# A graph layer with weighed order statistics: the weighed slots added on TensorE, three classes summed on ScalarE, GpSimd left with the products

**Trace summary.** One profiled execution on the slowest core, in us unless ns is written; L12 is line 12 of the kernel. 1 busy time (PEld: TensorE's weight loads), 2 busy tenths in 40 slices (PEclk: granted clock), 3 DMA queues, 4 the chain that ended last, 5 costly groups with the idle time before them and its releaser, 6 DMA issues.

```text
span 187.9 us, 4746 instructions; the slowest of 8 cores (184.0 to 187.9 us)
## 1 busy us (share of the span) xinstructions
PE 135.7 (72%) x1683; PEld 102.9 (55%) x1683; DVE 164.4 (87%) x849; ACT 78.5 (42%) x183; POOL 80.3 (43%) x100
## 2 busy tenths in 40 slices
PE   3498999767988799976918999859368490668240
PEld 1245664434976688976915557646257370646130
DVE  4545989899799999999999999999999999999720
ACT  1217878998299184942200338512241201132010
POOL 6200000082008999600000007998899607267813
PEclk9999999999999999999996999999755867585555
DMA  7799000000000000000000000000100000000000
GB/s 143 235 318 271 15 0 0 3 0 0 0 7 0 3 2 3 0 5 3 3 2 3 0 2 3 0 0 19 30 14 3 0 0 3 0 2 7 28 10 21
DMA packets 3339, 5.46 MB, mean 29 GB/s; under 512 B 1904, under 2 KB 2032, under 8 KB 3312
## 3 DMA queue, kind: packets, MB, share of 16 engines
q1 hardware_dynamic: 2208, 2.49, 5.1%
q10 hardware_dynamic: 592, 2.10, 3.6%
q0 software_dynamic: 512, 0.53, 1.1%
HBM read 4.85 MB, written 0.26 MB: 27 GB/s over the span
## 4 chain that ended last, share of the span: by engine, by line
DVE 60%; PE 18%; issue 7%; POOL 6%; ACT 3%; DMA 3%; POOLq 0%; DVEq 0%; ACTq 0%
DVE early L781 19%; DVE adj_in L753 16%; DVE early L814 8%; DVE found L809 7%; PE pair L961 5%; PE pair L958 4%; POOL out L477 4%; DVE key L622 3%; DMA adj_in<-in_adj 3%; PE pair L1008 2%; PE pair L1118 2%; DVE edge_t L753 2%; PE pair L936 2%; POOL early L448 1%; ACT apart L1271 1%
## 5 line engine op out<-in xcount | busy, mean ns | idle before, releaser
L1118 PE MATMUL pair<-adj_in,feat_hi 128*64 128x360 f16 (+11 forms) x208 | 31.4, 326 | 17.5 <-DVE adj_in L753 17.5
L781 DVE TENSOR_TENSOR early<-early 128x120 f32<-128x120 f32 (+12 forms) x130 | 39.5, 363 | 0.8
L1023 PE MATMUL pair<-perm,key 128*128 128x240 f16 (+3 forms) x256 | 27.7, 266 | 5.0 <-ACT key_t L1313 2.8
L1118 PE MATMUL pair<-adj_in,feat_lo 128*64 128x360 f16 (+11 forms) x208 | 31.2, 323 | 0.0
L753 DVE TENSOR_SCALAR adj_in<-key_t 128x80 f16<-128x80 f16 (+8 forms) x147 | 31.1, 295 | 0.0
L448 POOL TENSOR_TENSOR early<-early,coef 128x120 f32<-128x120 f32 (+10 forms) x17 | 10.3, 635 | 46.4 <-DVEq L785 39.4
L1023 PEld LDWEIGHTS pair<-perm,key 128*128 128x128 f16 x256 | 22.8, 103 | 8.5 <-issue 7.2
L1118 PEld LDWEIGHTS pair<-adj_in,feat_hi 128*64 128x64 f16 x208 | 14.6, 122 | 21.6 <-DVE adj_in L753 10.2
L814 DVE MATCH_REPLACE8 early<-found,early 128x31 f32<-128x31 f32 (+7 forms) x115 | 21.2, 194 | 0.0
L1337 ACT COPY early<-pair 128x480 f32<-128x480 f32 (+14 forms) x19 | 8.8, 463 | 28.4 <-PE pair L1118 28.4
L809 DVE MAX8 found<-early 128x8 f32<-128x31 f32 (+8 forms) x163 | 19.4, 189 | 0.3
(11 more groups left out here) (157 smaller groups left out, 295.5 us busy)
## 6 DMA issues: line engine op xcount, KB each, us to landing
adj_in<-in_adj SPq DMA_DIRECT2D x4, 512.0 KB, 8.9
adj_in<-in_adj ACTq DMA_DIRECT2D x4, 512.0 KB, 14.1
x_in<-in_x SPq DMA_DIRECT2D x1, 256.0 KB, 17.3
x_in<-in_x,node_at POOLq DMA_INDIRECT x8
out<-centred,node_at POOLq DMA_INDIRECT x8
w<-in_L_gnn_W SPq DMA_DIRECT2D x3, 32.0 KB, 9.1
bias<-in_L_gnn_b SPq DMA_DIRECT2D x1, 32.0 KB, 7.8
mask_u<-in_nodemask ACTq DMA_DIRECT2D x1, 1.0 KB
```

What stands on the lines that cost most here:

```text
L781: step.did(dve.tensor_tensor(slots_of(side(k, to), c.cols, piece, by), slots_of(side(k, a), c.cols, piece), slots_of(side(k, b), c.cols, p ...
L1023: last = pe.matmul(sorted_ps[n % 2][:, 0:2 * (b - a)].rearrange("p (h j) -> p h j", h=2), key[:, t, m * P:(m + 1) * P], perm[:, t, :].rear ...
L1118: last = pe.matmul(gather_ps[i % 2][h * C:(h + 1) * C, own_cols:n], part[:, t, :], source[:, t, h, :], start=t == 0 and part is feat_hi an ...
```

**Starting point.**

| what | value |
|---|---|
| time, median of 3 runs | 189.13 us (188.99 to 190.1) |
| the profiled execution's own time | 189.63 us, span of its slowest core 187.9 us |
| busy over the span | VectorE 87%, TensorE 72%, GpSimd 43%, ScalarE 42% |
| chain that ended last, share of VectorE | 60% |
| GpSimd at the 12-slot class, and at the residual | 137.56 to 145.82 us, and 145.97 to 148.93 us |
| GpSimd at the 8-slot class | 155.80 to 160.78 us |
| GpSimd at the 6-slot and 4-slot classes | 165.49 to 170.84 us |
| VectorE: last MAX8 class summed | 179.1 us |
| last store issued on GpSimd | 183.96 to 184.91 us |

**Computes.**

```python
# x (8, 1024, 64), adj (8, 1024, 1024), per graph:
h = relu(layernorm(x))
adj_d = adj with every skip-th neighbour of a node dropped (both ways), self kept
s = sort over the neighbours of a node of h, in each of the 64 features; nv = number of neighbours
agg = 0
for tau, w in zip((0.25, 0.5, 0.75), (0.25, 0.5, 0.25)):
    pos = tau * max(nv - 1, 0); lo, hi, frac = floor(pos), ceil(pos), pos - floor(pos)
    agg += w * (s[lo] + frac * (s[hi] - s[lo]))
out = x + (relu((h + agg) @ W1 + b1) @ W2 + b2) * mask
```

**Change tried.**

- For the classes 9 to 13 GpSimd keeps the products and gives up the additions. TensorE adds the slots: one float32 matmul with an identity matrix for each weighed slot, accumulated in PSUM, and ScalarE copies the sum to SBUF.
- For the classes 8, 7 and 6 VectorE gives up the products and sums. GpSimd multiplies them, and ScalarE sums each column by an ACTIVATE (Relu, the values are not negative) that accumulates: 36 of them.
- On VectorE the MAX8 rounds of the large classes are placed anew, so that 2, 2, 3, 3 and 1 rounds lie after the one-hots of the 16-slot class and the networks of the 16-, 12-, 8- and 6-slot classes; 3 are left after the last network (before: 4, 3, 2, 1, 0 and 4). Two comparisons of counts and `rooms` come earlier.
- The gathers of x by GpSimd wait for the one-hots of the 12-slot class, and then go beside the network of the 16-slot class; they had followed the sums of that class.
- In the MLP the parts that take `own` go ahead of those that take `agg`, one ScalarE activation serves both halves of a block, and in the last block only the columns of the MAX8 classes wait for VectorE's last sums.

```diff
@@ -47,7 +47,7 @@
 MEETS_IN = (3, 0, 1, 3, 0, 1, 0, 1)
-LARGE_UNTIL = (4, 7, 9, 10, 11, 12, 13)
+LARGE_UNTIL = (2, 4, 7, 10, 11, 12, 13)
...
@@ -211,7 +211,8 @@
 BLOCKS = (1, 2, 3, 0)
-SUMS_FOR = (3, 4, 5, 5)
+TOP8_END = KLASS[BY_TOP8 - 1].end
+WEIGHED_ON_POOL = (8, 7, 6, 9, 10, 11, 12, 13)
...
@@ -234,9 +235,10 @@
          *coefficients(8), *rows(1, 5, 6), *coefficients(7), *rows(1, 6, 7), *coefficients(6), *rows(1, 7), ("nodes", 0), ("counts", 1),
-         *rows(2), ("counts", 2), *mixed(gathers(*LARGE, 9), coefficients(*LARGE)), *mixed(gathers(10), coefficients(9)),
-         *mixed(rows(3), coefficients(10)), ("counts", 3), *gathers(11), *rows(4), ("counts", 4), *mixed(gathers(12), coefficients(11)),
-         *gathers(13), *coefficients(12, 13)]
+         *rows(2), ("counts", 2), *mixed(gathers(*LARGE, 9), coefficients(*LARGE)), ("reduce", 8), *mixed(gathers(10), coefficients(9)),
+         *mixed(rows(3), coefficients(10)), ("counts", 3), ("reduce", 7), *gathers(11), ("reduce", 6), *rows(4), ("counts", 4), ("add", 9),
+         *mixed(gathers(12), coefficients(11)), ("add", 10), *coefficients(12), ("add", 11), *gathers(13), *coefficients(13),
+         ("first", 0), ("own parts", 1), ("second", 0), ("add", 12), ("add", 13)]
...
@@ -439,23 +450,20 @@
 
-            def sum_class(n):
-                k = NETWORKS[n]
+            def weigh_class(k):
+
                 c = KLASS[k]
                 pool.wait_ge(coef_copied, LAST_COEF[k] + 1)
+                if c.top8:
+                    pool.tensor_tensor(top_of(k), top_of(k), coef[:, COEF_AT[k]:COEF_AT[k] + c.weighed * c.cols], ALU.mult)\
+                        .then_inc(weighed, 1)
+                    return
                 for i in range(2):
                     for piece in pieces([s for s, at in enumerate(c.side[0:c.weighed]) if at == i]):
                         steps.did(pool.tensor_tensor(slots_of(side(k, c.most), c.cols, piece), slots_of(side(k, i), c.cols, piece),
-                                                            slots_of(coef[:, COEF_AT[k]:COEF_AT[k] + c.weighed * c.cols], c.cols, piece), ALU.mult))
-
-                weighed, left_slots = side(k, c.most), c.weighed
-                while left_slots > 1:
-                    steps.wait()
-                    half, left_slots = left_slots // 2, left_slots - left_slots // 2
-                    to = weighed[:, 0:half * c.cols] if left_slots > 1 else agg[:, c.first:c.end]
-                    steps.did(pool.tensor_tensor(to, weighed[:, 0:half * c.cols],
-                                                 weighed[:, left_slots * c.cols:(left_slots + half) * c.cols], ALU.add))
-
+                                                     slots_of(coef[:, COEF_AT[k]:COEF_AT[k] + c.weighed * c.cols], c.cols, piece), ALU.mult))
+                steps.wait()
+                pool.engine_nop().then_inc(weighed, 1)
...
@@ -479,6 +487,7 @@
                 pool.wait_ge(nodes_known, 2)
+                pool.wait_ge(onehot_made, DVE_CHUNKS.index(LAST_CHUNK[10]) + 1)
...
@@ -489,15 +498,21 @@
 
-            for n, ready in enumerate((1, 2, 3, 5, 5)):
-                pool.wait_ge(class_sorted, ready)
-                sum_class(n)
-                steps.wait()
-                pool.engine_nop().then_inc(classes_summed, 1)
-                if n == 0:
-                    gather_x()
-                if n == 1:
-                    residual()
+            pool.wait_ge(tops_made, 1)
+            for k in (8, 7, 6):
+                weigh_class(k)
+            gather_x()
+            pool.wait_ge(class_sorted, 1)
+            weigh_class(9)
+            pool.wait_ge(class_sorted, 2)
+            weigh_class(10)
+            residual()
+            pool.wait_ge(class_sorted, 3)
+            weigh_class(11)
+            pool.wait_ge(class_sorted, 4)
+            weigh_class(12)
+            pool.wait_ge(class_sorted, 5)
+            weigh_class(13)
...
@@ -836,20 +847,14 @@
 
-            def weigh_all(classes):
-                done = {(k, KLASS[k].cols - 1): step.n for k in classes}
-                for since in range(2):
-                    for k in classes:
-                        weigh(k, since, done)
-
-            def finish(piece, ready=y_made, done=out_made):
+            def finish(piece, ready=y_made, done=out_made, made_ps=y_ps):
                 for i in (2 * piece, 2 * piece + 1):
                     h, b = MLP_BLOCKS[i]
                     at = h * 4 + b
                     dve.wait_ge(ready, 2 * piece + 2)
                     if not i:
                         dve.wait_ge(rest_made, 1)
-                    dve.scalar_tensor_tensor(out=y[:, at, :], in0=y_ps(i), scalar=mask_at[:, at:at + 1], in1=rest[:, at, :],
+                    dve.scalar_tensor_tensor(out=y[:, at, :], in0=made_ps(i), scalar=mask_at[:, at:at + 1], in1=rest[:, at, :],
...
@@ -888,10 +893,12 @@
             wide_one_hots(range(len(POOL_CHUNKS)))
-            weigh_all([8, 7, 6])
             make_one_hots(LAST_CHUNK[5], MOST_SLOTS)
             make_one_hots(LAST_CHUNK[9], MOST_SLOTS)
             counts_hot(1)
+            counts_hot(2)
+            step.wait()
+            dve.engine_nop().then_inc(tops_made, 1)
...
@@ -900,21 +907,20 @@
             top8(large, LARGE_UNTIL[2])
-            counts_hot(2)
             sort(11, LAST_CHUNK[12])
             make_one_hots(LAST_CHUNK[12], MOST_SLOTS)
             top8(large, LARGE_UNTIL[3])
             counts_hot(3)
+            counts_hot(4)
             sort(12, LAST_CHUNK[13])
             make_one_hots(LAST_CHUNK[13], MOST_SLOTS)
-            counts_hot(4)
-            sort(13, 0)
             top8(large, LARGE_UNTIL[4])
             rooms()
+            sort(13, 0)
+            top8(large, LARGE_UNTIL[5])
             finish(0)
-            top8(large, LARGE_UNTIL[5])
+            top8(large, LARGE_UNTIL[6])
             finish(1)
-            top8(large, LARGE_UNTIL[6])
...
@@ -1141,12 +1147,41 @@
 
-            def to_hidden(piece, values, start):
-
-                cols = slice(BLOCKS[piece] * P, (BLOCKS[piece] + 1) * P)
+            def add(k):
+
+                c = KLASS[k]
+                pe.wait_ge(ident_widened, 1)
+                pe.wait_ge(sorted_copied, len(RANGES) * TILES)
+                pe.wait_ge(weighed, WEIGHED_ON_POOL.index(k) + 1)
+                if NETWORKS.index(k):
+                    pe.wait_ge(agg_copied, NETWORKS.index(k))
+                for n in range(c.weighed):
+                    last = pe.matmul(agg_ps[:, c.first:c.end], ident_f[:, :], side(k, c.most)[:, n * c.cols:(n + 1) * c.cols],
+                                     start=n == 0, stop=n == c.weighed - 1)
+                last.then_inc(added, 1)
+
+            def own_part(piece):
+
+                if piece == 0:
+                    pe.wait_ge(weights_loaded, 16 * 5)
+                    pe.wait_ge(own_placed, len(OWN_FIRST))
+                if piece == 1:
+                    pe.wait_ge(gather_copied, len(CHUNKS))
+                    pe.wait_ge(coef_copied, len(COEFS))
+                    pe.wait_ge(counts_copied, len(RANGES))
+                if piece == 3:
+                    pe.wait_ge(relu_made, 2)
                 for h in range(2):
-                    last = pe.matmul(hidden_ps(2 * piece + h), w1[h * C:(h + 1) * C, :], values[h * C:(h + 1) * C, cols],
-                                     start=start, stop=False, skip_group_check=True)
+                    pe.matmul(hidden_ps(piece)[:, h, :], w1[h * C:(h + 1) * C, :], own[h * C:(h + 1) * C, BLOCKS[piece] * P:(BLOCKS[piece] + 1) * P],
+                              start=True, stop=False, skip_group_check=True)
+
+            def agg_part(piece, first=0, end=P):
+
+                at = BLOCKS[piece] * P
+                pe.wait_ge(agg_copied, (3, 4, 5, 2)[piece])
+                for h in range(2):
+                    last = pe.matmul(hidden_ps(piece)[:, h, first:end], w1[h * C:(h + 1) * C, :], agg[h * C:(h + 1) * C, at + first:at + end],
+                                     start=False, stop=False, skip_group_check=True)
...
@@ -1156,27 +1191,24 @@
 
-            def mlp_second(i, ready=relu_made, done=y_made):
+            def mlp_second(i, ready=relu_made, done=y_made, made_ps=y_ps):
                 pe.wait_ge(ready, i + 1)
-                pe.matmul(y_ps(i), hidden[:, i % 4, :], w2[:, :], start=True, stop=True).then_inc(done, 1)
+                pe.matmul(made_ps(i), hidden[:, i % 4, :], w2[:, :], start=True, stop=True).then_inc(done, 1)
 
             pe.wait_ge(dve_consts, 1)
             warm_up()
-            def mlp(piece):
-                pe.wait_ge(weights_loaded, 16 * 5)
-                pe.wait_ge(gather_copied, len(CHUNKS))
-                pe.wait_ge(coef_copied, len(COEFS))
+            def second_layer(piece):
+
                 if piece >= 2:
-                    pe.wait_ge(relu_made, 2 * piece - 2)
-                to_hidden(piece, own, start=True)
```

(112 more changed lines are left out.)

**Effect.** Change in run time: -4.1%.

The changed kernel took 182.31 us (median of 4 runs, 180.85 to 182.53) against 189.59 us beside it (188.99 to 190.1): ratio 0.959, 95% interval 0.952 to 0.967. The forecast was 181.7 us, within 178.5 to 186.

A forecast was written before the change was run, and what follows sets the result against it. The prediction took VectorE to bound the kernel where the change acts: 189.1 - 1.9 (products and sums) - 6.5 (GpSimd's slowing of VectorE) + 1 (a delayed gather's copy) = 181.7 us, within 178.5 to 186.

The forecast's parts named there:

- VectorE bounds the kernel: From 84 to 179 us, what leaves VectorE's queue or runs faster there comes off the end nearly one for one.
- The chain of waits: From 84 us to 179 us it runs almost wholly on VectorE, with a single wait of 5 us for a gather.
- The main cause: At the 12-slot and 8-slot classes, half of 13.3 us of GpSimd overlap with networks and one-hots returns, some 6.5 us.
- the products beside MAX8: GpSimd's products run beside VectorE's MAX8, which loses nothing; with the additions gone, some 6.5 us comes back.
- The residual of x: 2.9 us of work on GpSimd, which still meets VectorE's network of the 8-slot class.
- Products and sums of the classes 8, 7 and 6: These leave VectorE's queue, which takes 1.9 us off the time.
- The delays that were added: 36 accumulating activations, 0.25 us each, 9 us of ScalarE; those outside class 8 may delay a gather's copy by 1 us.
- the way to the other side: Additions waiting for GpSimd's products hold gathers; 8-, 6- and 4-slot networks each wait 4 us: 192 us; slower by over 1% 0.04.
- The 1 us feared for the small MLP blocks: Three small blocks pass GpSimd, TensorE and ScalarE beside two rounds and may hold VectorE for 1 us; not counted.
- The tail: Behind the last network one round fewer lies, but small MLP blocks may hold VectorE; counted as nothing.

**Why the prediction was right, and where a step missed.**

The forecast was 181.7 us and the kernel took 182.31 us, 7.3 us less than before (ratio 0.959, 0.952 to 0.967).

**VectorE bounds the kernel.** Right. Of a mean span that fell from 185.75 to 178.06 us, 7.9 us came off the stretch between VectorE's first wide one-hot and its last sum (98.95 to 91.04 us). Before that stretch 0.4 us were gained, after it 0.6 us were lost. The chain of waits that the forecast cites does not show this to the end: in the kernel before it passes at 165.5 us to GpSimd's sums of the 6-slot and 4-slot classes and its stores. But VectorE's last sum comes at 179.1 us, and the last block of the MLP, which needs it, is done 3.5 us later on that core. The granted clock of TensorE, mean over the span, was higher too (0.90 to 0.94 for 0.87); VectorE's idle time in its stretch went from 1.26 to 0.88 us, so anything that it waits for can account for 0.4 us of the gain.

**The main cause: GpSimd's elementwise work no longer meets VectorE's one-hots and networks.** Right, and shown. The forecast put it at 6.5 us. In the two traces the same one-hots, network operations and comparisons on VectorE take 5.9 us less (67.4 to 61.5 us), and MAX8 the same (22.4 us). Measured against the time that the same forms take while GpSimd is idle, those that overlap its elementwise work took 8.7 us longer before and 2.8 us longer after; for the others it is 2.0 us in both. With GpSimd's additions alone put back, the kernel took 185.42 us, and VectorE's stretch grew by 3.6 us. Three additions that nothing needs, put beside a network, made the kernel 183.86 us; put beside MAX8, 181.14 us. With the MAX8 rounds alone put back into their old places, VectorE's stretch grew by 2.3 us on cores 0 to 3, in one-hots and comparisons and not in the rounds. In the profile the sign of it is one form with two durations: two one-hots of 2048 columns take 2.37 us while GpSimd computes and 1.28 us while it doesn't.

This is what the Trainium skill states in "SBUF — State Buffer", section "Who interferes with whom": VectorE and GpSimd share one pair of SBUF ports; a VectorE instruction with two SBUF inputs contends with a GpSimd instruction that reads SBUF, one in a two-port performance mode contends with GpSimd, and one with a single input outside these modes does not. The traces agree in which operations lose: network operations (two inputs) and float16 one-hots lose, MAX8 (one input, 0.73 us for four either way) doesn't. That the one-hots, which have one input, run in such a mode, and which port is held, was not measured here.

**The step that missed: "the products beside MAX8".** Only the product of the 12-slot class ran there on every core. That of the 16-slot class waited for the eight gathers of x, which the change had put ahead of it, and met the next network on all eight cores: 1.2 us lost on VectorE, where it lost nothing before. On four of the cores the last gather took 10.5 us; on the slowest core the product took 3.87 us, where it took 1.70 us before. That of the 8-slot class waited for its coefficients. On cores 0 to 4 they came in time; on cores 5 to 7, three of the four cores on which ScalarE had stood still earlier (last section), it ran from 148.1 us or later, when MAX8's three rounds were over, and VectorE lost 0.5 us to it on the mean of all cores. With the gathers of x alone put behind the 16-slot product again, VectorE's stretch was 0.8 us shorter on cores 0 to 3.

**The residual of x.** The forecast let it meet the network of the 8-slot class as before. Its first half ran beside MAX8 instead, and what VectorE lost to the residual fell from 2.1 to 1.1 us. The 12-slot and 8-slot classes had cost VectorE 3.8 and 2.7 us, the 6.5 us of the forecast. So this term was sized right for what it counted, and the 5.9 us measured are, within rounding, 6.5 us less 1.2 and 0.5 us for the two products, plus 1.1 us for the residual and 0.1 us for the smallest classes.

**Products and sums of the classes 8, 7 and 6.** The forecast took off the 1.9 us that they took. VectorE's products and sums together fell by 1.6 us in the trace. With these three classes alone back on VectorE the kernel was only 0.9 us slower (183.23 us): 2.0 us of work came back, but 1.5 us went off networks and comparisons, because in that kernel the gathers of x started 2.3 us earlier against VectorE's own work. They did so as well in two kernels that left the three classes on GpSimd, so that run does not price this part alone.

**The delays that were added.** The forecast allowed 1 us for gathers' copies held up by ScalarE's sums. None shows: VectorE's idle time fell, and a sum took 0.20 us, not 0.25. Nor did the way to the other side that the forecast named come about, additions on TensorE that wait for GpSimd and hold the gathers until each network waits 4 us: the longest wait of VectorE in its stretch was 1.0 us, on one core. The 1 us feared for the small MLP blocks beside the last rounds didn't come either. So the sum missed in both directions, and that it came within 0.6 us of the measured time is in part luck.

**The tail.** Counted as nothing, and nearly so: the last block of the MLP and the last stores took 3.2 and 5.3 us before, 3.5 and 5.6 us after. In the profiled execution of the changed kernel cores 5 and 6 had 1.1 to 1.5 us more than the others in each of the two, and core 5 was the slowest; why, was not settled.

**What stays open.** The additions, the three classes and the rounds, each put back alone, and the place of the gathers come to 3.6 + 0.9 + 2.3 - 0.8 = 6.0 us of the 7.9 us (the last two on cores 0 to 3). That the rest is how they act together (with the old rounds, additions on GpSimd would meet networks that they miss now) is an argument and not shown: no kernel with all undone but one was run, and the earlier comparisons and the new order of the MLP were not undone. Also open is why the first gather of x starts 3.3 to 3.6 us after VectorE begins the 16-slot network in the changed kernel, and 1.1 us after it in three kernels close to it. A changed kernel with that earlier start should gain some 1 us more, an estimate from the 1.2 us at the 16-slot product, which falls to 0.2 us or less in those three.

**What to carry to other kernels.**

When two engines are both busy and one is the bound, compare the duration of one and the same form where the other engine works and where it is idle: the share that is lost (here about half), times the overlap, is what moving the other's work is worth, and it need not touch the bounding engine's list of operations. Place what must stay on GpSimd beside VectorE's operations that don't slow (here MAX8 and MATCH_REPLACE8), and check for each such piece, on every core, that its other inputs are there in time, or it slides into the next stretch. Work ahead of it in the same queue (here eight gathers, 10 to 20 us) counts as such an input. And before a run with one part undone is taken as the price of that part, look whether anything else moved with it (here the start of the gathers).

**What the runs showed of the hardware that was not expected.**

- A single indirect DMA of GpSimd takes 0.94 to 1.43 us beside float32 networks or MAX8, and 9.71 to 10.94 us when it is issued 0.5 to 1.5 us before VectorE makes float16 one-hots between network steps: it ends 1.6 to 1.8 us after the last of these one-hots. On four of the eight cores of the changed kernel the last gather of x slipped into this (10.5 us), on the others it was issued in time and took 0.94 us. The Trainium skill's "SBUF — State Buffer", section "SBUF: two separate sides", says that the descriptors of such a DMA are written by GpSimd, which is locked out while VectorE runs a two-port operation; the trace agrees with the lockout, though VectorE ran network operations between the one-hots, and the gather didn't pass then.
- An elementwise operation of GpSimd can be held in the same way: with the gathers behind the product, the first half of the residual took 7.94 us on core 0, beside one-hots, and 1.04 us on core 1. One of the three added additions beside a network took 11.12 us on core 1 (1.2 us free), and the first part of the 8-slot product 3.52 us on core 6 of the changed kernel (0.61 us free).
- On cores 4 to 7 of the changed kernel ScalarE stood still for 2.1 to 5.5 us at a time while the gathers of x ran, released by nothing that the core's own trace shows (timeline of ScalarE, core 7):

```profile
107.18 0.46 ACT L1402 CAST coef<-pair 128x360 f16<-128x360 f32 x1 [2.09 <-remote]
113.12 0.38 ACT L1361 ACTIVATE key_t<-pair 128x256 f16<-128x256 f32 x1 [5.49 <-remote]
```

  In the kernel before such a gap lay on cores 0, 1 and 3, at 131 to 136 us, also beside the gathers of x. VectorE's idle time in its stretch was 0.4 to 2.4 us on cores 4 to 7 of the changed kernel, and 0.4 to 1.0 us on the others. The cause of the gap was not tested.
